# Matmuls of a constant tile in four waits of TensorE, in a one-core ViT block with a mixture of experts

## The chip, the cores and the metric

The kernel runs on one core of one Trainium2 chip. The metric is the device time of one launch in microseconds (us); lower is better. Three timed executions and one profiled execution of the kernel before are at hand.

## What is computed

A tower of one block on 64 images of 3 x 64 x 64. Each image is cut into 16 patches of 16 x 16, so that there are 1024 tokens of width 128.

```python
h = patches(x) @ W.T + b                                   # 768 -> 128 per token
h = h + attention(layernorm(h))                            # 8 heads of 16, 16 tokens per image
n = layernorm(layernorm(h)); hn = n * ln_g + ln_b          # the inner one is called z below
top2, idx = top_k(hn @ w_r.T + b_r, 2); gates = softmax(top2)
mixed = sum over the 2 chosen experts of gate * (gelu(hn @ W1[e] + b1[e]) @ W2[e] + b2[e])
out = layernorm(h) + mixed                                 # 8 experts, hidden width 512
```

The kernel computes all of it in float32; only the counts and ranks of the router are in bfloat16.

## The kernel before, in words

The 1024 tokens are eight groups of 128, in two halves of four groups (512 tokens). Each engine has one list of instructions, written out by hand, and the engines meet at semaphores; every engine works its list strictly in order, so what stands behind a wait waits too.

**Loads.** SyncE (SP) issues the loads of the patch weights `wtok_sb` and of the patches `x_sb` (group 0 in two parts, then groups 1 to 7, L217 to L224), then the zero fill of the sort buffers and the eight experts' weights.

**Embedding and attention.** `patches(0)` and `patches(1)` (L493, products at L347) write banks 0 and 1 of PSUM. VectorE (`embedded`, L725) adds the bias and computes the layernorm statistics. The halves then follow one another through transposes (L354), q, k and v (L361, L366), scores (L380), the softmax on VectorE (L740 to L749) with the exponential on ScalarE (L588), the transposed weights spread over a block pattern on ScalarE (L594, L598), the weighted sum (`weighted`, L400) and the output projection (`project`, L409).

**Routing.** For each half: `residual` on VectorE (L766), two layernorms folded into one (L773 to L703), `router_rows` (transposes, L413), a copy on ScalarE (L608), `router` (L421), `choose` on VectorE (L786), `rank` on TensorE (L430, L432), `place` on VectorE (L805), which ends with the destination of each token (L821). GpSimd (POOL) then scatters the rows of the half into the sorted order with eight indirect DMAs (`sorted_x`, L311), and SP loads the sorted tiles back (L242, L243).

**Experts.** The sorted tokens of a half are 15 tiles of 128, three tiles a round. `slots(r)` transposes a round (L458), `up(n)` and `down(n)` are the two layers of tile n (L472, L482) with the gelu on ScalarE between them (L629). The expert's weights of a tile are copied into a ring on VectorE (`fetch`, L853). The result of each tile is scattered to its tokens by one indirect DMA on POOL (`pair_y`, L330), and after the last tile of a half SP loads the pairs back and VectorE adds them up with their gates (L886).

**The order on TensorE around the change.** Half 1's weighted sum, projection and router come late: after `project(0)` and `scores(1)` the list is

```python
score_rows(1)
pe.wait_ge(s_router, 32)
router_rows(0)      # waits for the second layernorm of half 0
router(0)           # waits for ScalarE's copy
pe.wait_ge(s_p, 2)  # half 1's softmax
transposes(bank[4], weights_of(1), s_pT)
rank(0)
weighted(1)         # waits for ScalarE's eight spreads
slots(0)            # waits for the sorted rows of half 0 to be back
project(1)
up(0)
```

and then the tiles follow, with `router_rows(1)` after tile 1's `down`, `router(1)` after tile 2's and `rank(1)` after tile 4's. `place(1)` needs `rank(1)`, and POOL's second set of eight scatters needs `place(1)`.

Bank 0 holds v of half 1 until VectorE has read it (semaphore `s_vp`), and is written again only by `project(1)`. Bank 7 is free until q and k of half 1. The tile `ones` is 128 x 128 bfloat16, filled with 1 by POOL at L268, which is the third step of `s_pool`.

Of the kernel before, what the change touches and what calls it, by code (L numbers as in the profile page):

```python
# [16 lines left out]
P = 128  # L17
# [4 lines left out]
HG = GROUPS // HALVES  # L22
# [29 lines left out]
def vit_tower(nc, x_t, w_tok, w_attn, rows, cols, w_router, b_router, w1, b1, w2, b2, sorted_x, pair_y, out):  # L52
# [5 lines left out]
    with ExitStack() as ctx:  # L58
        def sb(name, shape, dt=fp32):
            return ctx.enter_context(nc.sbuf_tensor(name, shape, dt))  # L60
# [23 lines left out]
        ones = sb("ones", [P, P], bf16)  # L84
# [72 lines left out]
        bank = [ctx.enter_context(nc.psum_tensor(f"bank{i}", [P, HT], fp32)) for i in range(8)]  # L157
# [178 lines left out]
        def _(pe):  # L336
            def patches(half):
                for j in range(HG):
                    g = half * HG + j
                    pe.wait_ge(s_x[g], 16)  # L340
                    for c in range(KC):
                        if g == 0 and c % (KC // 2) == 0:

                            pe.wait_ge(s_wtok[2 * c // KC], 16)
                            if c:
                                pe.wait_ge(s_x0b, 16)
                        last = nc.tensor.matmul(bank[half][:, j * D:(j + 1) * D], patches_sb[:, g, c], wtok_sb[:, c],  # L347
                                                start=(c == 0), stop=(c == KC - 1))
                    last.then_inc(s_patch, 1)

            def transposes(to, src, done):

                for j in range(HG):
                    last = nc.tensor.transpose(to[:, j * P:(j + 1) * P], src(j), ident[:])  # L354
                last.then_inc(done, 1)
# [14 lines left out]
            def scores(half):  # L370

                pe.wait_ge(s_qbd, Q_SHARE * (half + 1))
                pe.wait_ge(s_qbda, (HEADS - Q_SHARE) * (half + 1))
                pe.wait_ge(s_kt, half + 1)
                for j in range(HG):
                    for w in range(2):
                        for c in range(IPG // 2):
                            strip = slice(2 * SEQ * c, 2 * SEQ * (c + 1))
                            at = j * P + 2 * SEQ * c
                            last = nc.tensor.matmul(bank[3 + half][strip, j * P:(j + 1) * P],  # L380
                                                    k_two[:, half, w, at:at + 2 * SEQ],
                                                    q_bd[:, half, j * IPG + 2 * c + w].rearrange("p h s -> p (h s)"),
                                                    start=(w == 0), stop=(w == 1))
                last.then_inc(s_scT, 1)

            def score_rows(half):

                pe.wait_ge(s_stc, half + 1)
                transposes(bank[1 + half], lambda j: st_sb[:, half, j * P:(j + 1) * P], s_sc)

            def weighted(half):

                pe.wait_ge(s_pbd, sum(P_SHARE[:half + 1]))
                pe.wait_ge(s_pbda, IPG * (half + 1) - sum(P_SHARE[:half + 1]))
                pe.wait_ge(s_vp, half + 1)
                for j in range(HG):
                    for w in range(2):
                        for c in range(HEADS // 2):
                            strip = slice(2 * DH * c, 2 * DH * (c + 1))
                            last = nc.tensor.matmul(bank[5 + half][strip, j * P:(j + 1) * P], v_two[:, half, j, w, strip],  # L400
                                                    p_bd[:, half, j, 2 * c + w].rearrange("p i s -> p (i s)"),
                                                    start=(w == 0), stop=(w == 1))
                last.then_inc(s_pv, 1)

            def project(half):

                pe.wait_ge(s_at, half + 1)
                for j in range(HG):
                    last = nc.tensor.matmul(bank[(7, 0)[half]][:, j * D:(j + 1) * D], att_t[:, half, j * P:(j + 1) * P],  # L409
                                            wqkvo[:, 3], start=True, stop=True)  # L410
                last.then_inc(s_o, 1)

            def router_rows(half):  # L413

                pe.wait_ge(s_norm, HALVES + half + 1)
                transposes(bank[1 + half], rows_of(half), s_tr)

            def router(half):
                pe.wait_ge(s_hht, half + 1)
                for j in range(HG):  # L420
                    last = nc.tensor.matmul(bank[ROUTE_BANKS[half]][:, j * EXPERTS:(j + 1) * EXPERTS],  # L421
                                            hh_t[:, half, j * P:(j + 1) * P], wr_sb[:], start=True, stop=True)
                last.then_inc(s_lg, 1)

            def rank(half):


                pe.wait_ge(s_counts, half + 1)
                to = bank[ROUTE_BANKS[half]][:, 0:(HG + 1) * EXPERTS].rearrange("p (g e) -> p g e", e=EXPERTS)
                nc.tensor.matmul(to, below[:], both[:, half], start=True, stop=False)  # L430
                for j in range(1, HG + 1):
                    last = nc.tensor.matmul(to[:, j:HG + 1], ones[:], both[:, half, 0:HG + 1 - j], start=False, stop=(j == HG))  # L432
                last.then_inc(s_rank, 1)
# [17 lines left out]
            def slots(r):  # L451
                half, q = divmod(r, ROUNDS)
                pe.wait_ge(s_slots[half][min(q, 1)], 16)
                if r >= 2:

                    pe.wait_ge(s_slt, r - 1)
                for j in range(ROUND):
                    last = nc.tensor.transpose(bank[SLOT_BANKS[r % 2]][:, j * P:(j + 1) * P],  # L458
                                               slots_sb[:, half, q * ROUND + j, 0:D], ident[:])
                last.then_inc(s_st, 1)  # L460
# [26 lines left out]
            def rows_of(half):  # L487
                return lambda j: n_sb[:, half * HG + j, 0:D]

            def weights_of(half):  # L490
                return lambda j: e_sb[:, half, j * IPG:(j + 1) * IPG].rearrange("p i s -> p (i s)")

            patches(0)  # L493
            patches(1)
            pe.wait_ge(s_const, CONSTS)
            pe.wait_ge(s_wattn, 16)

            pe.wait_ge(s_norm, 1)
            transposes(bank[2], rows_of(0), s_tr)
            project_qk(0)  # L500
            project_v(0)
# [15 lines left out]
            project(0)  # L517
            scores(1)
            score_rows(1)
            pe.wait_ge(s_router, 32)  # L520
            router_rows(0)
            router(0)
            pe.wait_ge(s_p, 2)
            transposes(bank[4], weights_of(1), s_pT)
            rank(0)
            weighted(1)
            slots(0)
            project(1)
            up(0)
# [455 lines left out]
```

## Time and profile before

| what | us |
|---|---|
| three timed executions | 150.55, 150.78, 152.15 (median 150.78) |
| the profiled execution, device time | 152.07 |
| its span in the profile | 150.0 |
| TensorE matmul busy, in the span | 102.8 |
| VectorE / ScalarE / GpSimd busy | 79.3 / 62.6 / 60.2 |

The span is the time from the first to the last recorded instruction; the 2.07 us beside it are before and after it. Times in the rows below are from the span's start. PE is TensorE, PEld its weight loads, DVE VectorE, ACT ScalarE, POOL GpSimd, and SPq an issue on SyncE's queue. A float32 product appears as two instructions, so 48 products are "x96". In a timeline row the first number is the start and the second the time to the end of the last instruction of the row; the part in brackets is the idle time before it and what ended it. The granted clock of TensorE has two levels here, 1.00 (2.4 GHz) and 0.50 (1.2 GHz).

### The profile page before, as it was taken

The page shows a single profiled execution, that of the slowest core. Times are in us where ns is not written, and L with a number is a line of the kernel's source. Part 1 is how long each engine was busy: PE and PEld are TensorE (multiplying, and loading weights), DVE is VectorE, ACT ScalarE, POOL GpSimd, SP SyncE. Part 2 cuts the span into 40 slices and gives each one's busy share as a digit, 9 for nine tenths or more (in the row PEclk, how much of TensorE's full clock was granted, in tenths as well). Part 3 has the DMA queues.
Part 4 walks back from the last instruction along what each step waited for, and adds up shares of the span by engine and source line. Part 5 has one row for each costly group of instructions (what it writes and reads, how often), then busy time and mean ns, then how long its engine had stood idle before and what let it go on. Part 6 is the DMA issues. An engine that isn't in the chain of part 4 may idle for free.

```text
span 150.0 us, 2825 instructions
## 1 busy us (share of the span) xinstructions
PE 102.8 (69%) x966; PEld 94.1 (63%) x966; DVE 79.3 (53%) x269; ACT 62.6 (42%) x189; POOL 60.2 (40%) x72
## 2 busy tenths in 40 slices
PE   0699975934763604402999999995899999998000
PEld 0589953714642505302989999994499999997000
DVE  0000889578689776400689679760345545560032
ACT  2100018346512194500167667662366676675000
POOL 8800330000000017880000038787787877877500
PEclk9999999999997555555699999999999999999955
DMA  4999999995000001116300001118411125111153
GB/s 126 337 367 355 243 152 210 382 369 196 4 0 4 0 0 36 53 53 167 101 7 0 0 0 53 60 36 221 135 57 52 35 64 175 45 52 52 52 166 114
DMA packets 18412, 17.00 MB, mean 113 GB/s; under 512 B 3168, under 2 KB 14592, under 8 KB 18400
## 3 DMA queue, kind: packets, MB, share of 16 engines
q1 hardware_dynamic: 16352, 13.60, 32.7%
q0 software_dynamic: 1472, 3.03, 6.0%
q10 hardware_dynamic: 576, 0.21, 0.5%
q8 instruction: 7, 0.11, 0.4%
q14 instruction: 5, 0.04, 0.1%
HBM read 11.28 MB, written 5.55 MB: 112 GB/s over the span
## 4 chain that ended last, share of the span: by engine, by line
issue 34%; POOL 33%; PE 15%; DMA 10%; DVE 2%; ACT 2%; SPq 1%; POOLq 1%; DVEq 0%
POOL pair_y L330 20%; POOL sorted_x L311 11%; PE bank L347 4%; PE bank L472 4%; DMA x_sb<-in_x_t 4%; PE bank L482 3%; DMA x_sb<-sorted_x 2%; POOL hbo_sb L302 2%; ACT hid L629 2%; DMA sorted_x<-n_sb,dest 2%; DMA pair_y<-v_sb,ids 1%; DMA v_sb<-pair_y 1%; DVE hbo_sb L886 1%; PE bank L409 1%; PE bank L458 1%
## 5 line engine op out<-in xcount | busy, mean ns | idle before, releaser
L629 ACT ACTIVATE hid<-bank,wbuf 128x128 f32<-128x128 f32 x120 | 34.1, 369 | 33.1 <-PE bank L472 33.0
L311 POOL DMA_INDIRECT sorted_x<-n_sb,dest x16 | 17.3, 1082 | 58.6 <-DVE dest L821 33.5
L330 POOL DMA_INDIRECT pair_y<-v_sb,ids x30 | 31.7, 1056 | 9.0 <-issue 7.5
L472 PE MATMUL bank<-slots_t,wbuf 128*128 128x128 f32 x240 | 32.5, 280 | 0.7 <-DVE slots_t L858 0.7
L482 PE MATMUL bank<-wbuf,hid 128*128 128x128 f32 x240 | 31.9, 276 | 0.7 <-ACT hid L629 0.7
L472 PEld LDWEIGHTS bank<-slots_t,wbuf 128*128 128x128 f32 x240 | 29.8, 196 | 1.8 <-DVE slots_t L858 1.8
L482 PEld LDWEIGHTS bank<-wbuf,hid 128*128 128x128 f32 x240 | 29.2, 192 | 1.1 <-ACT hid L629 1.1
L853 DVE COPY wbuf<-experts 128x1028 f32 x30 | 21.2, 709 | 12.6 <-PE bank L482 9.0
L347 PE MATMUL bank<-wtok_sb,x_sb 128*128 128x128 f32 x96 | 14.9, 326 | 5.2 <-DMA x_sb<-in_x_t 5.2
L347 PEld LDWEIGHTS bank<-wtok_sb,x_sb 128*128 128x128 f32 x96 | 14.1, 237 | 5.8 <-DMA x_sb<-in_x_t 5.3
L858 DVE TENSOR_SCALAR slots_t<-bank,cols_sb 128x384 f32<-128x384 f32 x10 | 6.7, 674 | 12.4 <-PE bank L458 12.4
L458 PE MATMUL bank<-ident,x_sb 128*128 128x128 f32 x30 | 5.4, 291 | 10.5 <-DMA x_sb<-sorted_x 10.5
L458 PEld LDWEIGHTS bank<-ident,x_sb 128*128 128x128 f32 x30 | 3.7, 149 | 11.2 <-DMA x_sb<-sorted_x 11.2
L886 DVE SCALAR_TENSOR_TENSOR hbo_sb<-v_sb,gate,hbo_sb 128x128 f32<-128x128 f32 x16 | 4.6, 346 | 11.2 <-DMA v_sb<-pair_y 11.1
L400 PE MATMUL bank<-spread,v_two 128*32 128x128 f32 x128 | 5.6, 347 | 6.8 <-issue 4.8
L619 ACT ACTIVATE v_sb<-bank 128x128 f32 (+1 forms) x30 | 8.8, 292 | 1.3 <-PE bank L482 1.3
L400 PEld LDWEIGHTS bank<-spread,v_two 128*32 128x32 f32 x128 | 4.9, 141 | 7.0 <-issue 4.8
L729 DVE TENSOR_TENSOR h_sb<-bank,rows_sb 128x512 f32<-128x512 f32 x2 | 1.4, 692 | 14.2 <-PE bank L347 14.2
L562 ACT ACTIVATE y_t<-bank 128x512 f32<-128x512 f32 x2 | 1.2, 597 | 16.6 <-PE bank L354 16.6
L598 ACT ACTIVATE spread<-pt_sb,mask 128x512 f32<-128x512 f32 x11 | 7.0, 710 | 2.8 <-DVE pt_sb L755 2.7
L302 POOL TENSOR_TENSOR hbo_sb<-h_sb,rows_sb 128x512 f32<-128x512 f32 x2 | 2.5, 1270 | 12.8 <-DVE h_sb L729 12.8
L380 PE MATMUL bank<-spread,k_two 128*32 128x128 f32 x128 | 3.9, 274 | 1.9 <-DVE spread L710 1.9
(112 smaller groups left out, 112.2 us busy)
## 6 DMA issues: line engine op xcount, KB each, us to landing
experts<-in_w SPq DMA_DIRECT2D x16, 256.0 KB, 5.5
x_sb<-in_x_t SPq DMA_DIRECT2D x7, 384.0 KB, 7.5
sorted_x<-zeros SPq DMA_DIRECT2D x2, 975.0 KB, 15.5
x_sb<-sorted_x SPq DMA_DIRECT2D x2, 780.0 KB, 5.3
v_sb<-pair_y SPq DMA_DIRECT2D x8, 128.0 KB, 2.5
out_tokens<-hbo_sb SPq DMA_DIRECT2D x8, 64.0 KB, 1.7
pair_y<-v_sb,ids POOLq DMA_INDIRECT x30
x_sb<-sorted_x SPq DMA_DIRECT2D x2, 195.0 KB, 2.7
```

Source lines behind the costliest of these rows:

```text
L311: pool.indirect_dma_start(out=sorted_x[half], out_offset=bass.IndirectOffsetOnAxis(ap=dest[:, half, k, j:j + 1], axis=0), in_=n_sb[:, half ...
L330: pool.indirect_dma_start(out=pair_y[half], out_offset=bass.IndirectOffsetOnAxis(ap=ids[:, half, t:t + 1], axis=0), in_=y_sb[:, half, t], ...
L347: last = nc.tensor.matmul(bank[half][:, j * D:(j + 1) * D], patches_sb[:, g, c], wtok_sb[:, c], start=(c == 0), stop=(c == KC - 1))
L400: last = nc.tensor.matmul(bank[5 + half][strip, j * P:(j + 1) * P], v_two[:, half, j, w, strip], p_bd[:, half, j, 2 * c + w].rearrange("p ...
L458: last = nc.tensor.transpose(bank[SLOT_BANKS[r % 2]][:, j * P:(j + 1) * P], slots_sb[:, half, q * ROUND + j, 0:D], ident[:])
L472: last = nc.tensor.matmul(bank[HID_BANKS[n % 2]][:, c * P:(c + 1) * P], wbuf[:, n % RING, c * P:(c + 1) * P], slots_t[:, r % 2, b * P:(b + ...
L482: last = nc.tensor.matmul(bank[OUT_BANKS[n % 2]][:, 0:D], hid[:, n % 2, c], wbuf[:, n % RING, W2_AT + c * D:W2_AT + (c + 1) * D], start=(c ...
L598: nc.scalar.activation(spread_out(half, i), pt_sb[:, half], ACT.Copy, scale=mask16[:, i:i + 1]).then_inc(s_pbda, 1)
L619: nc.scalar.activation(y_rows[:, bass.ds(n * D, D)], bank[OUT_BANKS[par]][:, 0:D], ACT.Copy).then_inc(s_yo, 1)
L629: nc.scalar.activation(hid[:, par, c], bank[HID_BANKS[par]][:, c * P:(c + 1) * P], ACT.Gelu, bias=wbuf[:, buf * ROUND + b, B1_AT + c:B1_AT ...
L853: nc.vector.tensor_copy(wbuf[:, b], experts[:, bass.ds(e * BUNDLE, BUNDLE)]).then_inc(s_wcopy, 1)
L858: nc.vector.tensor_scalar(slots_t[:, buf], bank[SLOT_BANKS[buf]][:, 0:ROUND * P], cols_sb[:, 2:3], cols_sb[:, 3:4], ALU.mult, ALU.add).the ...
```

## The change

A helper multiplies the constant tile `ones` by itself, spread to 512 columns, into a bank that nobody reads at the time. It is called five times: eight such matmuls before the first patches (after a wait for `ones`), eight after `score_rows(1)` (after a wait that v of half 1 has been read from bank 0), three between `router_rows(0)` and `router(0)`, 14 between `rank(0)` and `weighted(1)`, and 34 between `weighted(1)` and `slots(0)`: 67 in all.

```diff
+            def keep_running(to, count):
+
+                for _ in range(count):
+                    nc.tensor.matmul(bank[to][:].rearrange("p (g t) -> p g t", t=P), ones[:],
+                                     ones[:].unsqueeze(1).to_broadcast([P, HG, P]), start=True, stop=True)
+
...
+            pe.wait_ge(s_pool, 3)
+            keep_running(7, 8)
             patches(0)
             patches(1)
...
             scores(1)
             score_rows(1)
+            pe.wait_ge(s_vp, 2)
+            keep_running(0, 8)
             pe.wait_ge(s_router, 32)
             router_rows(0)
+            keep_running(0, 3)
             router(0)
             pe.wait_ge(s_p, 2)
             transposes(bank[4], weights_of(1), s_pT)
             rank(0)
+            keep_running(0, 14)
             weighted(1)
+            keep_running(0, 34)
             slots(0)
             project(1)
             up(0)
```

## Rows read from the trace of the kernel before

**Rows 1.** The page: span, and the granted clock in 40 slices.
```profile
span 150.0 us, 2825 instructions
...
PEclk9999999999997555555699999999999999999955
```

**Rows 2.** Windows (us): busy of PE, PEld, DVE, ACT, POOL (x instructions), PEclk, DMA share, GB/s.
```profile
46.00:47.00 1.00, 0.51 (x4) 0.42 (x4) 1.00 (x5) 0.00 (x0) 0.00 (x0) 0.92 0.00 0
74.00:75.00 1.00, 1.00 (x10) 1.00 (x10) 0.96 (x7) 0.44 (x2) 0.00 (x0) 0.93 0.03 8
```

**Rows 3.** The same view, the stretch of the patches.
```profile
4.87:8.47 3.60, 3.27 (x12) 2.71 (x12) 0.00 (x0) 0.00 (x0) 1.97 (x2) 1.00 1.02 338
8.51:12.50 3.99, 3.99 (x18) 3.99 (x19) 0.00 (x0) 0.00 (x0) 0.00 (x0) 1.00 1.03 386
...
14.80:20.15 5.35, 5.35 (x50) 5.34 (x50) 4.54 (x22) 0.00 (x0) 1.27 (x1) 1.00 1.23 232
```

**Rows 4.** The chain that ended last: start us, us, what.
```profile
2.65 5.82 DMA x_sb<-in_x_t
...
8.51 6.28 PE bank L347 x36
...
14.89 0.70 DVE h_sb L729
...
55.72 1.13 POOL sorted_x L311
...
67.74 2.65 DMA x_sb<-sorted_x
...
88.50 0.97 POOL sorted_x L311
...
140.39 2.23 DMA pair_y<-v_sb,ids
```

**Rows 5.** Timeline of PE, 29 to 79 us.
```profile
29.37 1.98 PE L361 MATMUL bank<-y_t,wqkvo 128*128 128x512 f32 x4
...
43.66 0.66 PE L354 MATMUL bank<-ident,pt_sb 128*128 128x128 f32 x4 [0.72 <-ACT pt_sb L584]
46.49 0.78 PE L354 MATMUL bank<-ident,n_sb 128*128 128x128 f32 x4 [2.17 <-DVE n_sb L703]
48.14 1.87 PE L421 MATMUL bank<-wr_sb,y_t 128*128 128x8 f32 x8 [0.87 <-ACT y_t L608]
51.24 1.12 PE L354 MATMUL bank<-ident,e_sb 128*128 128x128 f32 x4 [1.23 <-DVE e_sb L749]
...
53.11 0.25 PE L432 MATMUL bank<-both,ones 128*128 128x32 bf16 x4
58.13 3.64 PE L400 MATMUL bank<-spread,v_two 128*32 128x128 f32 x64 [4.76 <-issue]
70.44 0.90 PE L458 MATMUL bank<-ident,x_sb 128*128 128x128 f32 x3 [8.66 <-DMA x_sb<-sorted_x]
71.13 1.91 PE L409 MATMUL bank<-wqkvo,q_t 128*128 128x128 f32 x8
...
77.07 1.06 PE L472 MATMUL bank<-slots_t,wbuf 128*128 128x128 f32 x8
77.97 1.06 PE L482 MATMUL bank<-wbuf,hid 128*128 128x128 f32 x8
```

**Rows 6.** Timeline of POOL: the constant tile `ones`.
```profile
0.98 0.20 POOL L268 MEMSET ones<- 128x128 bf16 x1
```

**Rows 7.** The last patch load (group 7, issued at 6.76): KB, us to landing.
```profile
x_sb<-in_x_t SPq DMA_DIRECT2D x1, 384.0 KB, 8.9
```

**Rows 8.** Timeline of DVE, both halves' routing.
```profile
50.49 0.69 DVE L749 TENSOR_TENSOR e_sb<-e_sb,rs 128x512 f32<-128x512 f32 x1
...
53.40 0.19 DVE L810 TENSOR_TENSOR more<-bank,full 128x32 f32<-128x32 f32 x1 [0.40 <-PE bank L432]
...
73.15 0.69 DVE L766 TENSOR_TENSOR h_sb<-bank,hbo_sb 128x512 f32<-128x512 f32 x1 [1.03 <-PE bank L409]
...
86.18 0.19 DVE L810 TENSOR_TENSOR more<-bank,full 128x32 f32<-128x32 f32 x1 [1.07 <-PE bank L432]
```

**Rows 9.** Timeline of ACT, the spreads of half 1's weights.
```profile
53.02 5.00 ACT L598 ACTIVATE spread<-pt_sb,mask 128x512 f32<-128x512 f32 x8
```

## The prediction

> **What bounds the kernel now.** I read the page's clock line first, then the chain that ended last, then PE's timeline beside the windows. The clock line [rows 1] shows one hole: TensorE has its full clock except from slice 12 to slice 19, about 46 to 74 us. The windows put the fall near 46.8 and the return near 74.1 [rows 2]: 0.92 and 0.93 over one us, at levels of 1.00 and 0.50. The start is a second slow stretch that the record does not show: it says 1.00 from zero, but the instructions betray it. In 8.51 to 12.50 PE was busy all the time and ran 18 instructions of the patches, 0.222 us each; in 14.80 to 20.15 it ran 50 in 5.35, 0.107 each [rows 3]. I take the first as the 1.2 GHz level; the rate turns at about 12.6.
>
> The chain [rows 4] says where this costs. Its first part is the landing of x for group 1 (2.65 + 5.82 = 8.47), the patches of the first half on PE to 14.79, and VectorE from 14.89. Its last part is POOL: eight scatters of half 0 from 55.72, the load of the sorted rows (67.74 + 2.65 = 70.39), PE from 70.44, and from 88.50 POOL almost without a pause (8 scatters, one addition, 30 scatters, 0.3 between them) to the last landing at 142.62. So the end moves with two things: when POOL's first scatters start, and how long it is from the sorted rows at 70.39 to the second scatters at 88.50. Everything behind 88.50 moves along.
>
> **The change, part by part.** *The price of one added matmul.* No row has a bf16 matmul of 512 columns. Bounds: the float32 one of 512 columns is two instructions, four of them in 1.98 with 0.59 for one, so about 0.46 from start to start at full clock (L361) [rows 5], and a bf16 product of the same columns is one instruction (four products "x4" at L432) of half the bytes, hence at most 0.46. From below, an instruction of 128 columns has a pitch of 0.11 (eight in 77.97 - 77.07 = 0.90) [rows 5], and 512 are not cheaper. I take half of the float32 instruction, 0.23 at full clock and 0.46 at half clock, since the bytes halve; the ends 0.11 and 0.46 (0.22 and 0.92 at half clock) stay for the range. The Trainium skill (TensorE: Matmul & The Clock Gate, section "Back-to-back issue gap") has N/2.4 + 2.5 ns at the high and N/1.2 at the low level, thus 0.216 and 0.427 for 512 columns; by it the 67 would be 14.5 us in place of my 15.4 at full clock, and the forecast the same.
>
> *Eight before the patches.* `ones` is there at 1.18 [rows 6]; the first product of x starts at 4.87 [rows 3], when the first part has landed. At half clock eight take 3.7 (1.7 to 7.4 by the ends), so they end at 1.2 + 3.7 = 4.9: they fit, with nothing to spare, and PE then goes on with the patches. If the clock is up by 8.47, the 84 instructions of groups 1 to 7 run at full clock. They took 8.51 to 20.15, 11.6 us; at the warm pitch of 0.1115 with 0.17 for the end of the last they take 9.5. Gain: 2.1. The loads allow it: the last lands at 6.76 + 8.9 = 15.7 [rows 7], and PE would come to its 12 instructions at about 16.6. VectorE's first instruction (14.89) [rows 4] and all behind it move up by as much, for between 20 and 46 us PE is at full clock and short of work anyway. Value 2.1; below, 0 if the clock isn't up or falls again in the two short waits for x (0.33 idle of 3.6 now [rows 3], about 2 when the twelve instructions there take half as long).
>
> *Eight, three, and the middle.* After half 1's score transposes end at 44.32, eight take 1.8 to 46.1 and PE's wait ends at 46.49 [rows 5]: free. Three take 0.7 of the 0.87 before the router at 48.14: free at full clock; at half clock 0.5 late. What does the clock bring here? Almost nothing, and this is a choice the rows force: between 46.5 and 55.7 the chain is VectorE's. Half 1's softmax ends at 51.18 (L749) [rows 8] while the router's product (48.14 + 1.87) is ready at 50.01 [rows 5], so a faster router saves nothing. The one wait on PE is the 0.40 before L810 [rows 8], of which full clock saves under 0.1. I count 0 (range -0.3 to 0.1). The faster transposes at 51.24 (0.66 for 1.12, as at 43.66) let ScalarE's spreads end at 57.5 and not 58.0 [rows 9], and `weighted(1)` takes 2.0 and not 3.6, but both end in PE's wait for the sorted rows.
>
> *Fourteen.* From 53.3 they take 3.2 (6.4 at half clock) and stand before `weighted(1)`, which waits for ScalarE until 57.6: free at full clock; at half clock 2.1 late, hidden by the 8.66 idle before 70.44 [rows 5].
>
> *Thirty-four.* From 59.6 (full clock) they take 7.8 and end at 67.4; from 61.8 (half clock until then) they would end by 70.39 if the mean pitch is under 8.6/34 = 0.25. POOL's scatters and their landing end at 70.39 whatever PE does. What is left idle is 1 to 3 us in place of 8.66. If the clock is full at 70.4, PE's stretch from there to the clock's return at 74.1, 3.7 us at half rate, shrinks to 1.85: slots 0.33 for 0.7, projection 0.89 for 1.71 to 1.9, the first `up` by as much again. VectorE's residual needs slots and projection: 70.39 + 0.33 + 0.89 + 0.17 = 71.8 and not 73.15 [rows 8], 1.3 earlier. Is VectorE then the bound? `rank(1)` stands in PE's list behind five tiles, and VectorE waited 1.07 for it (86.18) [rows 8]. PE comes to it 1.8 earlier, VectorE 1.3 earlier: 1.07 of slack covers the difference. Gain 1.75 (1.3 if VectorE were the bound).
>
> *Sum.* 2.1 + 0 + 1.75 = 3.85. The profiled execution took 152.07, span 150.0 and 2.07 around it; it becomes 148.2. It lies 1.29 above the median of the three, near the slowest of them. Their spread of 1.6 has the size of these slow stretches, so the median may have less of them to give back: I take 0.4 off, and 150.78 - 3.45 = 147.3.
>
> **Rivals.** *The clock drops again before the sorted rows.* An idle piece of 1 to 3 us is left, and also the stretch from 49 to 53 has only 1 us of PE work and no burst. For it: the fall at 46.8 came when PE had done 0.66 from 43.66 and 0.3 from 46.49 in some 3 us [rows 2, 5], so gaps of that size suffice. Against it: the wait of 1.98 before 46.49 is preceded by others like it at full clock. Then only the start gains: 150.78 - 2.1 = 148.7. The Trainium skill (same page, "HAM oscillation — how this bites in real kernels") has a rule that speaks this way: a burst followed by an idle wait puts the engine back to the low level, and the next burst starts slow again. The trace agrees in that the clock fell after the waits around 44 to 46.5; by that rule the answer hangs on the idle piece before 70.4.
>
> *The start gives nothing.* At full clock the first twelve instructions leave PE idle for about 2 of 3.6 us before 8.47, so it may fall again. Only the later gain: 150.78 - 1.75 = 149.0.
>
> *The constant matmuls do not lift the clock.* For it: `weighted(1)` kept PE busy for 3.64 us and the clock stayed at 0.50 until 74.1 [rows 2, 5], so being busy is not enough; its tiles use 32 of 128 columns of the array. Against it: the bursts use all 128, as the products do that lifted it after 70.44. Then nothing changes: 150.8.
>
> *The bursts stand in the way.* Place: the 34 before `slots(0)`. They become the bound from a mean pitch of 0.25 if they start at 61.8, or 0.32 from 59.6. At the upper end, 0.46, they take 15.6 and end at 75.2, 4.8 late; the first eight would end at 1.2 + 7.4 = 8.6 and the 96 patch instructions at full clock at 19.4 instead of 20.15, 0.7 gained; the full clock gives back 1.75. Sum: 4.8 - 0.7 - 1.75 = 2.35 slower, 153.1. The same follows from a low clock through all 34 at my 0.46.
>
> **How the numbers follow.** Both gains 0.50 (147.3; its own range 146.2 to 148.4); only the start 0.20 (148.7); only the later 0.12 (149.0); neither 0.12 (150.8); bursts in the way 0.06 (153.1). About 1% (1.5 us) is what a measurement tells from no change, so 149.3 is the edge: the first case and most of the next two are faster, 0.50 + 0.17 + 0.10 = 0.77 with the rest, 0.05, and neither's 0.12 within 1%, 0.17; slower 0.06. Range 145.9 to 150.0: it leaves out the last two cases, 0.18.
>
> **What would show it.** In the timeline after: bursts near 0.23 pitch; patches of groups 1 to 7 at 0.11 from 8.5 on, VectorE's first addition near 12.8 and not 14.89; POOL's first scatter near 53.6; a clock line without the hole, or one that returns before 68.3; sorted rows back near 68.3, second scatters near 84.6; from there to the end the same 61.5 us. Wrong would be: a burst that ends after the load it waits beside, a first scatter that moved by other than 2.1, or a distance from the load's landing to the second scatters that stays at 18.1.

## The result, and the profile after

| | kernel before | changed kernel |
|---|---|---|
| executions | 20 | 20 |
| median, lowest to highest (us) | 150.84, 149.86 to 154.86 | 151.34, 148.68 to 155.97 |
| ratio | | 0.989, 95% interval 0.986 to 0.993 |

The ratio compares, for each kernel, the executions within 1.5% of its fastest, which are 8 of the twenty of the changed kernel and 17 of the twenty of the kernel before; over all twenty the changed kernel's median is 0.3% above that of the kernel before. The forecast was 147.3 in a range of 145.9 to 150.0, so both readings are short of it: a gain of 1.1% where 2.3% were expected, and a median outside the range. A second set of twelve executions gave 0.994 (0.989 to 0.999), from 149.13 to 153.8, with a median 0.4% below that of the kernel before beside it. By the medians of all executions no gain is shown. What stands out is the spread: 7.3 us for the changed kernel against 5.0.

The profiled execution of the changed kernel took 152.82. Its page has these lines (compare [rows 1]; each of the 40 digits is a slice of 3.8 us):

```profile
span 151.1 us, 2959 instructions
...
PE 118.8 (79%) x1033; PEld 99.3 (66%) x1033; DVE 79.4 (53%) x269; ACT 62.9 (42%) x189; POOL 59.8 (40%) x72
...
PEclk9977999999999758999699999999599999999955
```

The one wide hole is gone, and four narrow ones stand in its place, each one to three slices wide. The windows around their starts (busy us by engine with instructions, then the granted clock, DMA share and GB/s; compare [rows 2]):

```profile
9.00:10.00 1.00, 1.00 (x8) 0.81 (x8) 0.00 (x0) 0.00 (x0) 0.00 (x0) 0.90 1.04 409
10.00:11.00 1.00, 1.00 (x6) 1.00 (x6) 0.00 (x0) 0.00 (x0) 0.00 (x0) 0.50 1.07 382
...
50.00:51.00 1.00, 0.00 (x0) 0.00 (x0) 0.93 (x3) 0.00 (x0) 0.00 (x0) 0.88 0.00 0
71.00:72.00 1.00, 1.00 (x7) 1.00 (x8) 0.42 (x1) 0.00 (x0) 0.00 (x0) 0.62 1.14 327
105.00:106.00 1.00, 0.82 (x5) 0.82 (x6) 0.00 (x0) 0.00 (x0) 0.70 (x2) 0.69 1.12 330
```

The clock fell at 9.8, 50.8, 71.2 and 105.4. PE's timeline says what lies before each (start, length, then in brackets the idle time before; compare [rows 5]):

```profile
1.24 3.59 PE L354 MATMUL bank<-ones 128*128 128x512 bf16 x8 [1.24 <-POOL ones L268]
5.04 1.56 PE L347 MATMUL bank<-wtok_sb,x_sb 128*128 128x128 f32 x6 [0.20 <-DMA x_sb<-in_x_t]
8.31 12.18 PE L347 MATMUL bank<-wtok_sb,x_sb 128*128 128x128 f32 x90 [1.71 <-DMA x_sb<-in_x_t]
...
33.97 0.66 PE L360 MATMUL bank<-ident,e_sb 128*128 128x128 f32 x4 [2.27 <-DVE e_sb L762]
...
37.52 1.95 PE L406 MATMUL bank<-spread,v_two 128*32 128x128 f32 x64 [2.00 <-DVE spread L771]
...
44.51 1.89 PE L354 MATMUL bank<-ones 128*128 128x512 bf16 x8
...
51.60 1.11 PE L360 MATMUL bank<-ident,e_sb 128*128 128x128 f32 x4 [2.20 <-DVE e_sb L762]
...
53.58 5.15 PE L354 MATMUL bank<-ones 128*128 128x512 bf16 x14
58.66 1.96 PE L406 MATMUL bank<-spread,v_two 128*32 128x128 f32 x64
60.54 7.51 PE L354 MATMUL bank<-ones 128*128 128x512 bf16 x34
70.87 0.59 PE L464 MATMUL bank<-ident,x_sb 128*128 128x128 f32 x3 [2.81 <-DMA x_sb<-sorted_x]
71.26 1.92 PE L415 MATMUL bank<-wqkvo,q_t 128*128 128x128 f32 x8
...
105.18 0.76 PE L464 MATMUL bank<-ident,x_sb 128*128 128x128 f32 x3 [3.17 <-DMA x_sb<-sorted_x]
```

There is an idle piece before or around every fall: 1.71 us before the second part of x, 2.20 until half 1's softmax is ready (the fall at 50.8 lies inside it), 2.81 after the 34, 3.17 before the sorted rows of half 1. The reverse doesn't hold: the waits of 2.27 before 33.97 and of 2.00 before 37.52 were followed by no fall. The projection at 71.26 took 1.92 where it took 1.91 before: the burst of 34 ran at full clock, ended at 68.05, and the clock was lost again 0.4 us after the rows came. The chain of this execution:

```profile
56.08 1.13 POOL sorted_x L311
...
88.82 0.97 POOL sorted_x L311
...
98.44 3.98 DMA sorted_x<-n_sb,dest
102.44 2.70 DMA x_sb<-sorted_x
...
141.45 2.22 DMA pair_y<-v_sb,ids
```

From the first scatter to the second set it is 32.7 us, as before (88.50 - 55.72 = 32.8) [rows 4].

**One table for everything.** The end is a sum of four pieces: the start of VectorE's first addition, from there to the first scatter, to the ninth scatter (the second set), and to the last scatter of pairs; 9.5 to 9.7 us follow. Each line is one profiled execution, from the timelines of VectorE and POOL.

| kernel (run) | addition | to 1st scatter | to 2nd set | to last | span |
|---|---|---|---|---|---|
| before | 14.9 | 40.8 | 32.8 | 51.9 | 150.0 |
| before (e12) | 12.8 | 43.4 | 33.4 | 52.8 | 152.0 |
| before (e13) | 15.1 | 41.3 | 32.7 | 51.9 | 150.6 |
| changed | 15.2 | 40.8 | 32.7 | 52.6 | 151.1 |
| changed (e9) | 12.0 | 40.8 | 32.6 | 52.3 | 147.4 |
| start only (e1) | 14.6 | 40.8 | 32.7 | 51.6 | 149.3 |
| later only (e2) | 14.9 | 40.8 | 32.5 | 52.7 | 150.5 |
| start filled (e3) | 13.6 | 40.8 | 32.7 | 52.0 | 148.7 |
| later filled (e4) | 16.5 | 42.6 | 31.4 | 51.9 | 152.1 |
| both filled (e5) | 12.7 | 42.6 | 31.5 | 52.0 | 148.4 |
| held (e6; e10) | 13.1; 12.4 | 40.8; 40.8 | 31.4; 31.4 | 51.6; 52.1 | 146.5; 146.3 |
| changed + half 1 (e7) | 13.6 | 40.8 | 32.7 | 51.9 | 148.6 |
| changed, 68 (e8) | 12.5 | 42.5 | 35.6 | 52.0 | 152.1 |
| held, first 8 (e14; e16) | 12.3; 11.8 | 40.8; 40.8 | 31.5; 31.2 | 51.6; 52.8 | 145.8; 146.1 |
| held, no start (e11; e15; e17) | 13.2; 15.4; 14.6 | 40.8 in all | 31.4; 31.4; 31.5 | 52.1; 51.7; 52.0 | 147.1; 148.8; 148.5 |
| changed + early (e18) | 13.1 | 40.8 | 33.3 | 51.6 | 148.4 |

### The profile page after: what moved, and what is told of

Its sections match the earlier page's. It is cut to its first block, busy times and chain, and to the rows that moved or that the text cites. A ratio compares the mean times of both kernels' runs of the same rounds, so it can differ in the third digit from the quotient of the medians.

```text
span 151.1 us, 2959 instructions
## 1 busy us (share of the span) xinstructions
PE 118.8 (79%) x1033; PEld 99.3 (66%) x1033; DVE 79.4 (53%) x269; ACT 62.9 (42%) x189; POOL 59.8 (40%) x72
## 4 chain that ended last, share of the span: by engine, by line
PE 40%; issue 27%; DMA 15%; POOL 11%; ACT 2%; SPq 2%; DVE 1%; DVEq 0%; POOLq 0%; ACTq 0%
PE bank L478 14%; PE bank L488 12%; POOL sorted_x L311 10%; PE bank L347 8%; DMA sorted_x<-n_sb,dest 4%; DMA x_sb<-in_x_t 4%; DMA x_sb<-sorted_x 4%; PE bank L464 2%; ACT hid L642 2%; DMA v_sb<-pair_y 2%; DMA pair_y<-v_sb,ids 1%; PE bank L453 1%; PE bank L415 1%; SPq L250 1%; POOL pair_y L330 1%
## 5 line engine op out<-in xcount | busy, mean ns | idle before, releaser
L330 POOL DMA_INDIRECT pair_y<-v_sb,ids x30 | 31.3, 1044 | 10.1 <-issue 7.2
L478 PE MATMUL bank<-slots_t,wbuf 128*128 128x128 f32 x240 | 33.6, 286 | 0.0
L488 PE MATMUL bank<-wbuf,hid 128*128 128x128 f32 x240 | 32.5, 280 | 0.7 <-ACT hid L642 0.7
L478 PEld LDWEIGHTS bank<-slots_t,wbuf 128*128 128x128 f32 x240 | 30.9, 202 | 1.1 <-issue 0.8
L488 PEld LDWEIGHTS bank<-wbuf,hid 128*128 128x128 f32 x240 | 29.9, 196 | 1.1 <-ACT hid L642 1.1
L354 PE MATMUL bank<-ones 128*128 128x512 bf16 x67 | 19.0, 444 | 1.2 <-POOL ones L268 1.2
L347 PEld LDWEIGHTS bank<-wtok_sb,x_sb 128*128 128x128 f32 x96 | 13.2, 224 | 3.2 <-issue 1.9
L347 PE MATMUL bank<-wtok_sb,x_sb 128*128 128x128 f32 x96 | 13.7, 311 | 1.9 <-DMA x_sb<-in_x_t 1.9
L354 PEld LDWEIGHTS bank<-ones 128*128 128x128 bf16 x67 | 7.1, 110 | 10.6 <-issue 4.5
L302 POOL TENSOR_TENSOR hbo_sb<-h_sb,rows_sb 128x512 f32<-128x512 f32 x2 | 2.5, 1272 | 13.2 <-DVE h_sb L742 13.2
L406 PE MATMUL bank<-spread,v_two 128*32 128x128 f32 x128 | 3.9, 274 | 2.0 <-DVE spread L771 2.0
## 6 DMA issues: line engine op xcount, KB each, us to landing
sorted_x<-zeros SPq DMA_DIRECT2D x2, 975.0 KB, 15.4
```

What stands on the lines that cost most here:

```text
L330: pool.indirect_dma_start(out=pair_y[half], out_offset=bass.IndirectOffsetOnAxis(ap=ids[:, half, t:t + 1], axis=0), in_=y_sb[:, half, t], ...
L354: nc.tensor.matmul(bank[to][:].rearrange("p (g t) -> p g t", t=P), ones[:], ones[:].unsqueeze(1).to_broadcast([P, HG, P]), start=True, sto ...
L478: last = nc.tensor.matmul(bank[HID_BANKS[n % 2]][:, c * P:(c + 1) * P], wbuf[:, n % RING, c * P:(c + 1) * P], slots_t[:, r % 2, b * P:(b + ...
L488: last = nc.tensor.matmul(bank[OUT_BANKS[n % 2]][:, 0:D], hid[:, n % 2, c], wbuf[:, n % RING, W2_AT + c * D:W2_AT + (c + 1) * D], start=(c ...
```

## The experiments

All compute the whole reference; they differ only in the calls of the helper. Theory: the constant matmuls lift the clock, and each gain is kept only while PE has no wait of some 2 us after them. Rivals: the start or the later bursts alone carry or spoil the result; PE isn't the bound where the clock is; bursts get in the way.

**e1, e2: half of the change each.**

```diff
             pe.wait_ge(s_pool, 3)          # e1 keeps these two lines and drops
             keep_running(7, 8)             # the bursts of 8, 3, 14 and 34;
                                            # e2 the other way round
```

> Only the eight constant matmuls before the patches stay. Theory A (the clock is lifted by them, but PE then waits for x in 5 to 8.3 us and loses it again in most executions): patches end near 20 us as before, and the time is that of the kernel before, ratio 0.995 to 1.003. Rival B (the start gains and the later bursts give it back): ratio 0.985 to 0.988, patches of groups 1 to 7 at 0.11 us each and VectorE's first addition 2 us earlier, near 12.8.

Measured: 0.998 (0.991 to 1.004), as theory A had it. In its profile the eight lifted the clock and the waits for x lost it: groups 1 to 7 from 8.58 took 11.27 us, the clock of the record falls in the first window:

```profile
8.00:9.00 1.00, 0.64 (x5) 0.45 (x4) 0.00 (x0) 0.00 (x0) 0.00 (x0) 0.87 1.02 371
...
12.00:13.00 1.00, 1.00 (x11) 1.00 (x10) 0.00 (x0) 0.00 (x0) 0.00 (x0) 0.93 0.99 394
```

> Only the four later bursts (8, 3, 14, 34) stay. Theory A: this carries all of the gain that the changed kernel has, ratio 0.987 to 0.993, with executions that spread over 2 to 4 us, by whether the clock survives the idle piece before the sorted rows. Rival B: ratio 0.998 to 1.01, since PE is late somewhere or POOL sets the end anyway.

Measured: 0.997 (0.992 to 1.003), between the two forecasts, so theory A's share for the later bursts was too high; the clock fell at 49.7, 70.2 and 104.3, and the scatters' distance is 32.5. Neither half alone can be told from no change.

**e3, e4: the same halves with the waits filled.** e3 adds to e1, e4 to e2:

```diff
+                                keep_running(7, 5)      # e3, in patches, before x's second part
+                    if g == 1:
+                        keep_running(7, 4)              # e3, before group 1
...
+            keep_running(0, 8)                          # e4, after router(0)
-            keep_running(0, 34)
+            keep_running(0, 44)                         # e4
```

> As the first, with five more constant matmuls in the wait for the second part of x and four in the wait for group 1, so that PE never stops before group 1. Theory A: the clock holds, groups 1 to 7 run at 0.11 us an instruction from 8.5 us, VectorE's first addition starts near 12.8 instead of 14.9, and the time falls by 2.1 us, ratio 0.983 to 0.988. Rival B (the patches are bound by the landing of x, or a full clock there is worth nothing to the end): addition moves by less than 1 us, ratio 0.995 to 1.0. If a constant matmul ran at the low level through, the eighteen would end at 9 us and cost 0.5.

Measured: 0.997 (0.992 to 1.001), median 150.72 against 151.76. The mechanism is there: 84 instructions in

```profile
9.19 9.64 PE L351 MATMUL bank<-wtok_sb,x_sb 128*128 128x128 f32 x84 [0.69 <-DMA x_sb<-in_x_t]
```

against 11.6 before and 9.5 forecast. But group 1 landed 0.7 later than in the first profile, so the addition came at 13.6 and not 12.8; the ratio is a miss.

> As the second, with eight more after the router of half 0 and 44 instead of 34 before the sorted rows, so that the idle pieces are under 1 us. Theory A: the clock stays at 1.00 from 20 us to the sorted rows and behind them, the distance from their landing to the second scatters falls from 18.1 to 16.4 us, ratio 0.985 to 0.990 with less spread. Rival B: the distance falls but the time does not, since PE's earlier tiles only lengthen its wait for the sorted rows of half 1: ratio 0.995 to 1.003.

Measured: 0.987 (0.980 to 0.994). With no gap over 1.3 us between the router and the sorted rows the distance is 31.4, and 31.2 to 31.5 in all later kernels with 44: 1.3 to 1.6 less than the 32.8 of the kernel before. e4 changes two counts there at once (eight more after the router, and 44 for 34); e8 below tells them apart. The same profile has a loss that nobody had forecast: the clock fell at 35.4, and the first scatter came 42.6 after the addition.

**e5, e6: filled everywhere, without and with the waits at 24 to 37 us.**

```diff
+                if n == TILES - 1:                      # e5, e6: before half 1's sorted rows
+                    pe.wait_ge(s_gtc, HALVES)
+                    keep_running(0, 8)
...
+            keep_running(0, 7)                          # e6, before scores(0)
+            keep_running(0, 9)                          # e6, before half 0's transposes
+            keep_running(2, 8)                          # e6, before weighted(0)
```

> The waits for x filled as in the third run, the later ones as in the fourth, and eight more constant matmuls before the sorted rows of half 1 (14 tiles in, into bank 0 once the gates have been read from it). Theory A: the gains add up, 1.3 to 2.1 us at the start and 1.4 between the two sets of scatters, and the last stretch does not grow: ratio 0.974 to 0.982. Theory B (the two gains hide one another, or POOL's list sets the end): ratio 0.986 to 0.99, as the fourth run alone. If the clock falls between 20 and 45 us, as it did in the fourth run's profile, the first scatters come 1 to 2 us later after VectorE's first addition than 40.8.

> As the fifth, and bursts of 7, 9 and 8 in the three waits between 24 and 37 us (before the scores, before the transposes of half 0's weights, before half 0's weighted sum), so that no wait of PE over 1 us is left before 100 us but VectorE's chain of router and sort. Theory A: the same typical time as the fifth within 0.3%, with a smaller spread, since the fall seen at 35.4 us in the fourth run's profile cannot happen: first scatters 40.8 us after the first addition. Theory B (bursts in that stretch get in the way, or slow VectorE and ScalarE at PSUM): that distance grows by 0.3 us or more and the ratio is 0.3% or more above the fifth's.

Measured: e5 0.992 (0.987 to 0.996), above both of its forecasts, so the gains did not add up; e6 0.985 (0.980 to 0.990), and e6 again as e10. e5 lost the clock at 31.9 and with it 1.7 us to the first scatter; e6 has 40.8 there and mean clocks of 0.963 to 0.974 in all executions (0.84 to 0.89 in the kernel before). Its six executions spread over 1.2 us. e5's mean clocks are 0.930 to 0.964. The equality of e5 and e6 that theory A forecast is not borne out (medians 150.14 and 148.52, though the two intervals still touch): the waits at 24 to 37 seem to cost on the typical execution too.

**e7, e8: two single costs of the changed kernel.** e7 adds e5's eight before half 1's rows, e8 writes 68 for 34.

> The changed kernel and eight more constant matmuls before the sorted rows of half 1. It grew from 51.9 to 52.6 us between the second scatters and the last scatter of pairs, where the clock fell at 105.4 after PE's longer wait for these rows. Theory A (that fall is the cost): no fall near 105, and the stretch is back at 51.9. Rival (a late landing of the last scatter, 3.98 us in place of 2.6, is the cost): the stretch stays above 52.3 where the landing is late.

Measured: the last piece is 51.9, with no fall near 105. The rows came as late after the second scatters as in the changed kernel, 103.60 - 87.10 = 16.5 us against 105.18 - 88.82 = 16.4, so the landing is not the cost. The cost shows in POOL's group of pair scatters (busy, mean ns, then the idle time before them); the changed kernel, and e7:

```profile
L330 POOL DMA_INDIRECT pair_y<-v_sb,ids x30 | 31.3, 1044 | 10.1 <-issue 7.2 <-ACT v_sb L632 2.9
```

```profile
L330 POOL DMA_INDIRECT pair_y<-v_sb,ids x30 | 31.7, 1057 | 9.0 <-issue 7.5 <-ACT v_sb L635 1.5
```

POOL waited 1.1 us longer for the tiles in the profiled execution of the changed kernel. In e2 and e9 the clock fell at 104.3 and 101.6 as well and this idle time was 9.0, which is 0.3 before each of the 30 scatters: there the tiles were ready in time, so the fall by itself does not cost this. What else moves in this column of the table is POOL's own time for one scatter, 1044 to 1085 ns on average and thus up to 1.2 us in 30 (e12 and e16, with 52.8, have 1085 and 1084 and no fall at 105). So my expectation's 0.7 mixed two things: 1.1 for the wait, less a lucky mean of the scatters.

> The changed kernel with 68 in place of 34 before the sorted rows. At the pitch of 0.2175 measured at full clock the burst takes 14.8 us and ends near 75.4 instead of 68, 4.6 after the rows are back; the clock is full there and 1.7 us come back: the distance from the first to the second scatters grows from 32.7 to 35.4 to 36.0, and the time by 2.7 to 3.3 us. If PE were not the bound between the rows' landing and the second scatters, it would stay below 33.5.

Measured: 35.6 between the scatters, as forecast. Here the burst is what PE waits behind; there is no idle piece left before the rows are used:

```profile
59.26 14.85 PE L354 MATMUL bank<-ones 128*128 128x512 bf16 x68
73.94 0.49 PE L464 MATMUL bank<-ident,x_sb 128*128 128x128 f32 x3
```

So the rival in which bursts stand in the way is real, and its point lies between 44 and 68 matmuls; by an estimate it is near 50, since the 44 left 0.97 to 1.35 us idle in the profiles, which is four to six matmuls of 0.216. e8 has no burst after the router. Its page:

```profile
PEclk9999999975899569999999999999959999999955
```

The clock fell at 49.2, was back at 56.0 and then stayed up until 110.6. So it was enough that a burst reached up to the sorted rows; the eight more after the router that all kernels with 44 have are not needed for that.

**e9, e10, e11: the changed, the held and the held kernel without a start burst, on one chip.**

> The changed kernel itself once more, beside the held one on the same chip. Theory A (which wait costs the clock differs from execution to execution): a mean clock between 0.88 and 0.94, with the longer times at the lower clocks, and a ratio to the kernel before of 0.986 to 0.996.

> The held kernel once more. Theory A: clock 0.97 in all executions, the ratio again 0.980 to 0.990, and 0.5 to 1.5% under the changed kernel beside it. If the first result was luck with the landing of x, the ratio comes out at 0.99 or above.

> The held kernel without any burst before group 1: it prices the start inside a kernel whose clock holds everywhere else. Theory A: group 1 to 7 take 11.5 to 12.5 us instead of 9.6, all else as in the held kernel, 1.9 to 2.5 us slower than it (ratio to the kernel before 0.995 to 1.003 by its 31.4 between the scatters less what the rest gives, thus near 0.992 to 0.998). Rival (the start is bound by the landing of x): within 0.7 us of the held kernel.

Measured: 0.994 (0.989 to 0.999), 0.986 (0.980 to 0.991) and 0.986 (0.979 to 0.992). e9 is an execution of the changed kernel in which x came early and the start kept its clock, while the 34 again did not keep it. Its page and PE's timeline:

```profile
PEclk9999999999998569996899999997799999999855
```

```profile
7.63 9.64 PE L347 MATMUL bank<-wtok_sb,x_sb 128*128 128x128 f32 x84 [0.16 <-DMA x_sb<-in_x_t]
...
67.62 0.90 PE L464 MATMUL bank<-ident,x_sb 128*128 128x128 f32 x3 [2.96 <-DMA x_sb<-sorted_x]
```

e11 did as well as e10 without any start burst, a miss for theory A. In e11 x came early, PE never waited for it, and the clock rose without a burst before the patches ended; in e10 the nine fills stood in the way, group 1 starting at 8.13 with its data there at 7.05. e11 and e10:

```profile
4.76 13.67 PE L347 MATMUL bank<-wtok_sb,x_sb 128*128 128x128 f32 x96 [4.76 <-DMA x_sb<-in_x_t]
```

```profile
8.13 9.54 PE L351 MATMUL bank<-wtok_sb,x_sb 128*128 128x128 f32 x84
```

**e12 to e15: the kernel before again, and the start priced with the changed kernel's own eight.** e12 and e13 have no edit; e14 is e6 without the five and four of e3, e15 is e11 again.

> The kernel before, profiled again, to see how much its start moves by itself. Group 1 of x landed between 7.05 and 9.55 us in the eleven profiles so far (8.45 in the first one of before). Theory C (the executions differ mainly by that landing and little by the clock): VectorE's first addition moves with it between 13.2 and 15.6, while the distances behind it (40.8 to the first scatters, 32.7 from there to the second ones) stay within 0.2. Rival (the clock phases make the spread): those distances differ by 0.5 us or more.

> The kernel before once more, with the same expectation as its first repeat: first addition between 13.2 and 15.6 with the landing of x, the distances 40.8 and 32.7 within 0.2, if the landing makes the spread; other distances if the clock does.

Measured: first additions at 12.8 and 15.1; but the distances are 43.4 and 33.4, and 41.3 and 32.7. Theory C fails: the clock moves what follows, and here the start too, for group 1 landed at 8.03 and 8.33, only 0.3 apart. The patches of e12 and of e13 (of these, 90 and 84 instructions):

```profile
6.74 11.33 PE L347 MATMUL bank<-wtok_sb,x_sb 128*128 128x128 f32 x90 [0.35 <-DMA x_sb<-in_x_t]
```

```profile
8.38 11.96 PE L347 MATMUL bank<-wtok_sb,x_sb 128*128 128x128 f32 x84 [0.33 <-DMA x_sb<-in_x_t]
```

The kernel before loses its clock between 24 and 37 us too, in some executions; e12's page, and half 0's weighted sum, which took 1.95 at full clock in the changed kernel (37.52):

```profile
PEclk9999999985589555555589999999999999999655
```

```profile
35.09 3.64 PE L400 MATMUL bank<-spread,v_two 128*32 128x128 f32 x64 [1.76 <-DVE spread L758]
```

> The held kernel with only the changed kernel's own eight before the patches, without my nine inside the waits for x. When x lands early those nine stood in its way (group 1 started at 8.13 with x there at 7.05). Theory C: with an early landing the clock holds by itself and the first addition starts near 12.0; with a late one it falls and it starts at 14.5 to 15.3; ratio 0.980 to 0.990, not to be told from the held one.

> The held kernel without any burst at the start, once more. If the start is worth 1 us or more on average, its ratio comes out 0.5% or more above that of the one beside it with the eight; if the two are within 0.3% again, the start gains too little to be measured, and the later bursts carry the gain.

Measured: 0.981 (0.975 to 0.986), and 0.996 (0.991 to 1.001) without the eight. e14 has the lowest ratio of all, though its interval overlaps those of e4, e6, e10 and e11. e11, e15 and e17 are one kernel and gave 0.986, 0.996 and 0.983, and the intervals of the last two do not meet: a difference of under about 1% between two kernels isn't shown by one pair. e14's page and PE's timeline before the sorted rows:

```profile
PEclk9999999999999999999999999999999999999855
```

```profile
56.95 9.67 PE L354 MATMUL bank<-ones 128*128 128x512 bf16 x44
67.97 0.55 PE L464 MATMUL bank<-ident,x_sb 128*128 128x128 f32 x3 [1.35 <-DMA x_sb<-sorted_x]
68.36 1.06 PE L415 MATMUL bank<-wqkvo,q_t 128*128 128x128 f32 x8
```

The wait before the rows is 1.35 in place of 2.81, and the projection behind them takes 1.06 in place of 1.92.

**e16, e17, e18: that pair again, and the early waits alone.** e18 is the changed kernel with e6's bursts of 7, 9 and 8.

> The held kernel with the changed kernel's eight before the patches, once more. If it is the best version, its ratio to the kernel before is again 0.977 to 0.987.

> The same without the eight, a third time. Over the profiles so far VectorE's first addition starts at 14.7 us on average in seven kernels without a start burst and at 13.4 in six with the eight alone: 1.3 us, so the ratio should come out 0.7 to 1.0% above the one beside it. The first two times said nothing and 1.6%.

> The changed kernel and only the three bursts between 24 and 37 us. It prices the fall of the clock at 31 to 36 us, seen in five of fifteen profiles, where the first scatters came 41.3 to 43.4 us after the first addition in place of 40.8. If a third of the executions lose 0.5 to 2.6 us there, this gains 0.3 to 0.9 us on average: 0.2 to 0.6% under the changed kernel's 0.989 to 0.994, and the distance is 40.8 in the profile. The fall before the sorted rows stays, with 32.7 between the scatters.

Measured: e16 0.981 (0.974 to 0.988), e17 0.983 (0.976 to 0.990), e18 0.987 (0.980 to 0.994). e14's ratio repeats; e17's 0.7 to 1.0% over e16 is a miss. The start burst's price over the three pairs is 0.0 (e10 and e11, where it is the eight and nine more), 1.6 and 0.2% by the ratios; over profiles the addition starts at 14.7 on average in eight without a start burst (12.8 to 16.5) and at 13.1 in eight with the first eight matmuls (11.8 to 15.2): about 1.5 us, with a scatter from the landing of x larger than itself. That scatter can be taken out, by counting from the landing of group 1 (issued at 2.65) to the first addition:

| kernels | landing to addition, us |
|---|---|
| eight alone, clock kept (e7, e8, e9, e14, e16, e18) | 4.44 in each |
| eight alone, clock lost (changed, e1) | 6.07 in both |
| no start burst (before, e2, e4, e11, e12, e13, e15, e17) | 4.79 to 6.97, mean 6.19 |

So the eight give 1.75 where the clock is kept and 0.1 where it is lost, 1.3 on average (6.19 - 4.85). e18 against the changed kernel's 0.989 and 0.994 has the sign that was expected, inside the intervals; its distance of 33.3 goes with a low clock from 67.8 to 74.6.

## Why the prediction was wrong

**The reading of the bound was right.** The end moved with the pieces of the table, and the sum closes in every line. *The price of a burst matmul* was near: 34 in 7.51 with 0.38 for one give a pitch of 0.216 at full clock, and the first eight (3.59, the first ones 0.63 long) 0.42 at half; I had 0.23 and 0.46. The trace agrees with the figures that the Trainium skill gives (TensorE: Matmul & The Clock Gate, "Back-to-back issue gap"). *The constant matmuls lift the clock*: shown, by the rise inside the 14 (half clock until 57.6) and by the held kernels; the rival that they don't is dead.

**The failed step is the later gain, 1.75.** I counted it as kept, though my own text left "1 to 3 us" idle behind the 34. It was 2.8 to 3.4, and the clock was lost between 67.5 and 71.2 in all five profiled executions with the 34 (changed, e9, e2, e7, e18); the distance between the scatters stayed at 32.5 to 33.3, against 32.7 to 33.4 in the kernel before, so the 1.75 was not gained. That is my first rival ("the clock drops again before the sorted rows"), to which I gave 0.20. The trace of before spoke for more: the fall at 46.8 came after an idle piece of 2.17 before 46.49 (my text has 1.98 for it). Its price was near: 148.7 over 150.78 is 0.986, measured 0.989 and 0.994. The rule of the Trainium skill that stood beside it (TensorE: Matmul & The Clock Gate, "HAM oscillation — how this bites in real kernels"), a burst and then an idle wait, speaks for this rival. The trace agrees: the 34 ended at 68.05, 2.81 idle followed, and the projection ran at half clock.

**The size of that gain was 1.3 to 1.6, not 1.75.** With 44 the distance fell from 32.8 to 31.2 to 31.5. The kernel before, and e14, where PE goes on after the sorted rows (at 70.44 and 67.97):

```profile
78.86 0.60 PE L354 MATMUL bank<-ident,n_sb 128*128 128x128 f32 x4
...
85.88 0.18 PE L430 MATMUL bank<-both,below 128*128 128x40 bf16 x1
```

```profile
74.86 0.60 PE L360 MATMUL bank<-ident,n_sb 128*128 128x128 f32 x4
...
82.01 0.18 PE L436 MATMUL bank<-both,below 128*128 128x40 bf16 x1
```

From the rows to `router_rows(1)` it is 8.42 and 6.89, to `rank(1)` 15.44 and 14.04: PE gained 1.5 on the first way, where I had 1.8, and 0.1 of it was gone by `rank(1)`. Slots and projection took 0.39 and 1.00 from start to start at full clock, where I had 0.33 and 0.89. VectorE's residual moved by 1.2 where I had 1.3 (2.71 after the rows, then 1.55). Its wait before L810 stayed at 1.07, so the end of this stage is still PE's `rank(1)`.

**The start, 2.1, had the right mechanism and size and a missing condition.** Where the clock held, 84 instructions took 9.64 (9.5 forecast). In two of the eight profiles with the first eight it fell in the waits for x and gave nothing (6.07 from landing to addition, against 6.19 on average without), as my second rival said; the mean gain is 1.3. I had put one full 2.1 into the sum.

**What I left out.** "Between 20 and 46 us PE is at full clock" was one execution's luck. In five of the twelve profiles without early bursts (two of the three of the kernel before among them) the clock fell between 31.9 and 35.4, for 0.5 to 2.6 us on the chain. And the wait for half 1's sorted rows became a place where the clock is lost, which cost 1.1 us in the profiled execution of the changed kernel and nothing in e9. Why these rows came later after the second scatters in the changed kernel, e2, e7 and e9 (15.9 to 16.5 us) than in the kernel before (14.9 to 15.1) and in e18 (14.8) is open: in the changed kernel it sits in the landing of the last scatter, 3.98 in the chain above, and no run isolates its cause.

**The spread was misread.** I took 0.4 off since the spread of the three executions "has the size of these slow stretches". In the kernel before the recorded clock sorts the times only weakly: of 92 executions, nine at 0.842 to 0.855 have a median of 152.8 and 52 at 0.87 and above one of 151.3, and in the last set there is no order (153.2 at 0.884 and 150.5 at 0.860). In the changed kernel it sorts them better: of the 21 executions with a clock on record, the nine up to 150.33 lie at 0.916 to 0.938, and eleven of the twelve longer ones at 0.879 to 0.918. The landing of group 1 of x, 7.05 to 9.55 over the profiles, moves the start of everything with it, by up to 2.5 us, and the clock during the patches moves it by as much again (4.44 to 6.97 us from that landing to the addition). One profiled execution was too little to add terms of 2 us to.

**What stays open.** A start gain of 1.3 and nothing later would make the changed kernel 1.3 us shorter. The ratios say 1.6 and 0.9, but the medians of all executions say 0.5 longer and 0.6 shorter. The late rows of half 1 and POOL's wait of 1.1 could be a part of the difference; no run shows how often they occur.

## What to carry to other kernels

Filler matmuls for the clock must reach up to the work. Here a burst that ended some 3 us before the work it was meant for gave nothing, since the engine was at the low clock again when the work came, and a burst that outlasted the wait cost more than the clock gave back. Size it so that a wait of about 1 us is left (0.97 to 1.35 kept the clock here), and fill every wait of that kind on the path, those in stretches that look fast in one profile as well. Take several profiles before pricing a clock effect, and split the span at fixed events (here four, and the landing of the input), so that a stage's change can be told from the arrival of the input. In this kernel the changed counts gave 0.6 and 1.1% by the ratios, the held counts 1.5% (e6, e10), 1.9% with the first eight alone (e14, e16) and 0.4 to 1.7% without a start burst.

## What the runs showed of the hardware that was not expected

- The weighted sum of 32-column tiles, 3.64 us at half clock, was sometimes followed by a rise and sometimes not. In the kernel before `weighted(1)` at 58.13 was followed by none until 74.1, and in e12 `weighted(0)` at 35.09 by none until 43.0. But in e5 and e8 the clock was back at 38.7 and 39.0, just as or after `weighted(0)` ended, so the tile's width, by which my third rival explained the first case, doesn't decide it by itself. During the 14 constant matmuls of the changed kernel (from 53.58, 5.15 us) it rose at 57.6. e5 and e8:

```profile
35.08 3.64 PE L410 MATMUL bank<-spread,v_two 128*32 128x128 f32 x64 [1.18 <-DVE spread L779]
```

```profile
34.73 3.64 PE L406 MATMUL bank<-spread,v_two 128*32 128x128 f32 x64 [1.55 <-DVE spread L771]
```

- Single idle pieces of 1.7 to 3.2 us were followed by a fall in some executions and not in others of the same program (the waits for x of 1.71 and 1.38 in the changed kernel and e1: lost; of 1.92 and 1.43 in e7 and e18, whose instructions up to there are the same: kept; the 2.27 before half 0's weights in the kernel before: a fall in e12 and e13, none in the first profile); in the held kernels, with none over 1.4 us between the patches and the sorted rows, the record has no fall before 135 us in five of seven profiles and one at 105.8 and 107.3 us in the other two (e11 and e17).
- The landing of the same 384 KB load varied by 2.5 us between executions (7.05 to 9.55), more than the 1.6 us that the changed kernel's 1.1% is.
